# A vision tower on one core: new orders in attention, convolution and the pattern layer, recall joined with its norm, and a 40-rung selection

## The chip, the cores and the metric

The kernel runs on one core of a Trainium2 chip, in single precision. The metric is the device time of one execution in microseconds (us). The core's engines work side by side, each through its own queue of instructions: PE (TensorE) multiplies matrices, DVE (VectorE) works elementwise and on row selections, ACT (ScalarE) evaluates functions, POOL (GpSimd) helps, and SP issues most DMAs. They meet only at semaphores.

## The reference, cut to what matters

64 images of 176x208 become 144 tokens each (143 patches of 16x16 and one class token) of width D = 128. Then come four residual blocks, each behind a layer norm. What is computed in the parts that change:

```python
# L0 attention: 8 heads, linear in the sequence, inner layer norm, then a two-layer MLP
q, k = exp(clip(_ln(x) @ qw + qb)), exp(clip(_ln(x) @ kw + kb))
y = x[..., None] + _ln(einsum(q, cumsum(k (x) v)) / einsum(q, cumsum(k)))
out = relu(relu(y.reshape(B, L, D * H) @ w1 + b1) @ w2 + b2) + x
# L1 memory: convolution over 4 tokens, unit-length query, scan over the 64 images
xc = conv_general_dilated(x, conv_w, padding=[(3, 0)], groups=D) + conv_b
q = l2norm(xc @ q_w.T)
w1, w2 = w1 * alpha - 0.01 * eta, w2 * alpha - 0.01 * eta        # per image
o = q + gelu(q @ w1) @ w2
# L1 patterns: three activations, each cut to its largest values in a row
a = gelu(x @ input_patterns.T)            # 512 wide, the largest 64 stay
p = gelu(a_top @ process_input_weights.T) # 256 wide, the largest 128 stay
agg = softmax(p_top) @ process_values     # 64 wide
o = gelu(agg @ output_input_weights.T)    # 512 wide, the largest 64 stay
out = o_top @ output_patterns
```

(Names shortened. Between attention and memory stands a mixture of 8 experts, untouched by the change.)

## The kernel before

The hidden state stays on the chip as `hT`, 128 features by 64x144 tokens. The stages run one after the other: embedding, attention, experts, `convolve`, `gates`, `recall`, `renorm`, patterns. The order of each engine is written out by hand: every stage has one function per engine that issues the instructions of a step j in a fixed order, with waits on semaphores; a stage of several pipeline stages issues in one step parts that belong to different items (j, j-1, j-2). The helpers `both` and `three` unroll the ends of such a pipeline and put the middle in a loop of two steps. `PAIR` is two images (288 tokens), `QUAD` four (576).

- **Attention** (`attention`, lines 539 to 680 on PE) takes 32 pairs, one per cycle. PE's first MLP layer is `mlp1` (L547 to L549, three matmuls for each of 8 heads and 4 slices of w1) and its end on the plain input `mlp1_end` (L555 to L557), which waits for `xs_lo` from DVE. `mean` (L606) waits for a sum of heads by POOL (`zsum`). `scores` (L564) multiplies queries and keys, DVE masks them, and `head_inputs` (L578, L579) uses the masked scores. `center` (L646) subtracts the mean of a later pair.
- **`convolve`** takes 16 quads in three pipeline stages: centre, square and mean on PE and ACT; Ln and Exp on ACT for the inverse root; four taps on DVE; the query projection, its square, sum (L1299), Ln (L1264), Exp (L1265) and product (L1302). The centred values stay in PSUM until DVE has used them.
- **`recall`** takes the same quads: two scaled products on DVE, `hid` on PE, gelu (L1459) on ACT, two products, `out` on PE, two sums on DVE. **`renorm`** is a stage of its own after it: centre, Square (L1525), mean, Ln (L1529), Exp (L1531), product.
- **Patterns** take 24 chunks of 384 tokens, three tiles of 128 tokens, in windows j = -3 to 26; in window j DVE selects in PROC of chunk j, IN of chunk j+2 and OUT of chunk j-2. The middle windows are a loop of two. IN and OUT are found by `climb`: a threshold near the goal is computed from sign counts of ACT, then a ladder of 16 values below it is found from four quarters of the row. PROC is found by `select_proc`: `count` values are at or above a threshold, `togo = 128 - count` are still to be taken, and four rounds (MAX8, a mask, MATCH_REPLACE8, L2064 to L2072) over the whole row of 256 take them, so togo must lie in 0 to 32. Each selection writes a flag per tile into `far`; PE adds the flags over the partitions (L1902), DVE reads the sum, and a tile with a flag is selected again in full (`full`, L2137 to L2141, for PROC 16 rounds). ACT loads its tables twice a window, for exponentials and for gelu (L1974). At the end of its window PE turns the kept OUT rows of chunk j-3 (L1843) and multiplies them with the output patterns (L1851).

## Time and profile before

| what | us |
|---|---|
| median of 3 runs | 3451.04 (3449.67 to 3453.29) |
| profiled execution | 3454.85 |
| its span | 3452.7 |
| embedding, 0 to 126 | 126 |
| attention, 126 to 1310 | 1184 |
| experts, 1310 to 2093 | 783 |
| convolve, 2093 to 2237 | 144 |
| gates, 2237 to 2312 | 75 |
| recall, 2312 to 2390 | 78 |
| renorm, 2390 to 2490 | 100 |
| patterns, 2490 to the end | 963 |

Over the span PE is busy 2819.4 us (82%), DVE 2290.2 (66%), ACT 1831.4 (53%) and POOL 649.5 (19%). The granted clock of TensorE over the execution is 0.909 of full speed.

### The profile page before, as it was taken

The numbers are of one execution on the slowest core, as the hardware profiler recorded it, in microseconds if no ns is written. First come the engines' busy times: TensorE is split into PE (matmuls) and PEld (weight loads), VectorE is DVE, ScalarE is ACT, GpSimd is POOL, SyncE is SP. The second block draws the span as 40 slices with busy tenths as digits, with TensorE's granted clock in tenths as the row PEclk, the third lists the DMA queues.
The fourth block names the chain that finished last, engine by engine and source line by source line (L and its number), as shares of the span: only waits on it lengthen the run. The fifth ranks groups of instructions, "written<-read, shape, count | busy, mean of one in ns | idle before, by whom it ended". The sixth has DMA issues, their size and how long they took to land. (4 is left out here: it accounts for less than half of the span.)

```text
span 3452.7 us, 53842 instructions
## 1 busy us (share of the span) xinstructions
PE 2819.4 (82%) x15668; PEld 2375.0 (69%) x15668; DVE 2290.2 (66%) x7351; ACT 1831.4 (53%) x3923; POOL 649.5 (19%) x912
## 2 busy tenths in 40 slices
PE   8799999999999997999999996688555746676737
PEld 6478888888888886999999994365333535554535
DVE  4366666666666645666666665546178979999987
ACT  1255555555555544444444444442368757878745
POOL 0033343433333330000000000050011111211110
PEclk9899999999999998999999998898577868888868
DMA  8332323222222310000000000000000000000000
GB/s 312 102 80 59 75 57 74 62 69 68 63 74 58 76 32 38 1 0 0 0 0 0 0 0 6 0 0 0 14 1 3 6 5 5 8 5 7 5 5 12
DMA packets 99375, 119.53 MB, mean 35 GB/s; under 512 B 18409, under 2 KB 93425, under 8 KB 98866
## 3 DMA queue, kind: packets, MB, share of 16 engines
q1 hardware_dynamic: 98818, 117.36, 12.3%
q10 hardware_dynamic: 432, 0.85, 0.1%
q14 instruction: 90, 0.74, 0.1%
q8 instruction: 35, 0.57, 0.1%
HBM read 37.93 MB, written 4.72 MB: 12 GB/s over the span
## 5 line engine op out<-in xcount | busy, mean ns | idle before, releaser
L1005 ACT ACTIVATE moe_gel<-banks,moe_up_b 128x384 f32<-128x384 f32 x384 | 220.5, 581 | 365.7 <-PE banks L924 365.4
L1061 DVE SCALAR_TENSOR_TENSOR moe_hid<-banks,moe_up_b,moe_gel 128x384 f32<-128x384 f32 x384 | 235.0, 617 | 211.0 <-ACT moe_gel L1005 211.0
L547 PE MATMUL banks<-att_u_hi,att_m_lo 128*128 128x288 f32 x1024 | 320.9, 313 | 0.0
L548 PE MATMUL banks<-att_u_hi,att_m_hi 128*128 128x288 f32 x1024 | 303.0, 296 | 0.0
L549 PE MATMUL banks<-att_u_lo,att_m_hi 128*128 128x288 f32 x1024 | 302.6, 295 | 0.0
L932 PE MATMUL banks<-moe_w_down,moe_hid 128*128 128x128 f32 x2304 | 290.2, 276 | 1.2
L932 PEld LDWEIGHTS banks<-moe_w_down,moe_hid 128*128 128x128 f32 x2304 | 282.4, 191 | 5.7 <-issue 5.0
L922 PE MATMUL banks<-moe_x_hi,moe_w_lo 128*128 128x384 f32 x768 | 280.8, 366 | 4.3 <-POOL moe_x_lo L905 2.8
L924 PE MATMUL banks<-moe_x_hi,moe_w_hi 128*128 128x384 f32 x768 | 258.5, 337 | 0.0
L923 PE MATMUL banks<-moe_x_lo,moe_w_hi 128*128 128x384 f32 x768 | 258.2, 336 | 0.0
L496 POOL TENSOR_TENSOR att_zs<-att_z 128x576 f32<-128x576 f32 x128 | 201.3, 1593 | 199.0 <-ACT att_z L705 130.5
L1851 PE MATMUL banks<-pat_w_out,pat_outT 128*128 128x128 f32 x576 | 115.7, 365 | 125.5 <-ACT pat_outT L1966 125.5
L839 DVE TENSOR_TENSOR att_u_lo<-banks,att_u_hi 128x432 fp32r<-128x432 f32 (+1 forms) x192 | 105.9, 557 | 139.4 <-ACT att_u_hi L745 139.4
L547 PEld LDWEIGHTS banks<-att_u_hi,att_m_lo 128*128 128x128 f32 x1024 | 193.7, 189 | 4.2
L1851 PEld LDWEIGHTS banks<-pat_w_out,pat_outT 128*128 128x128 f32 x576 | 104.6, 272 | 133.3 <-ACT pat_outT L1966 133.1
L548 PEld LDWEIGHTS banks<-att_u_hi,att_m_hi 128*128 128x128 f32 x1024 | 193.9, 189 | 3.5
L549 PEld LDWEIGHTS banks<-att_u_lo,att_m_hi 128*128 128x128 f32 x1024 | 193.7, 189 | 0.0
L1075 DVE SCALAR_TENSOR_TENSOR moe_acc<-banks,moe_tokw,moe_acc 128x128 f32<-128x128 f32 x504 | 145.8, 345 | 34.1 <-PE banks L932 18.8
L578 PE MATMUL banks<-att_scores,att_xtok 128*128 128x432 f32 (+1 forms) x384 | 164.8, 516 | 0.0
L905 POOL TENSOR_TENSOR moe_x_lo<-moe_xn,moe_x_hi 128x384 fp32r<-128x384 f32 x24 | 25.0, 1040 | 725.5 <-ACT moe_x_hi L1038 725.5
L1821 PE MATMUL banks<-pat_w_proc,pat_keptT 128*128 128x256 f32 x576 | 149.9, 406 | 12.5 <-ACT pat_keptT L1918 12.5
L922 PEld LDWEIGHTS banks<-moe_x_hi,moe_w_lo 128*128 128x128 f32 x768 | 145.3, 189 | 21.0 <-DVE moe_hid L1061 11.4
(346 smaller groups left out, 7531.1 us busy)
## 6 DMA issues: line engine op xcount, KB each, us to landing
x<-in_x SPq DMA_DIRECT2D x32, 858.0 KB, 4.6
att_kk<-att_k_hi SPq DMA_DIRECT2D x256, 72.0 KB, 2.1
att_kk<-att_k_lo SPq DMA_DIRECT2D x256, 72.0 KB, 2.1
att_qq<-att_q_hi SPq DMA_DIRECT2D x256, 72.0 KB, 2.1
att_qq<-att_q_lo SPq DMA_DIRECT2D x256, 72.0 KB, 2.1
out_tokens<-pat_final SPq DMA_DIRECT2D x24, 192.0 KB, 2.1
fold_w<-in_att_w SPq DMA_DIRECT2D x1, 2048.0 KB, 17.1
moe_w_up<-in_moe_up SPq DMA_DIRECT2D x1, 2048.0 KB
```

The lines of the kernel that those rows point to most:

```text
L496: add = lambda out, a, b: nc.gpsimd.tensor_tensor(out, a, b, ALU.add)
L547: mm(out, w["m_lo"][:, m], u_hi[:, of_head(h)], start=h == 0, stop=False)
L548: mm(out, w["m_hi"][:, m], u_hi[:, of_head(h)], start=False, stop=False)
L549: last = mm(out, w["m_hi"][:, m], u_lo[:, of_head(h)], start=False, stop=False)
L578: mm(out, tok, sc[img][:, h0 * L:h1 * L], start=True, stop=False)
L922: mm(out, w_lo[:, cut], x_hi[par][:, :], start=True, stop=False)
L923: mm(out, w_hi[:, cut], x_lo[par][:, :], start=False, stop=False)
L924: last = mm(out, w_hi[:, cut], x_hi[par][:, :], start=False, stop=True)
L932: last = mm(bank[4 + e % 2][:, t * P:(t + 1) * P], hid[e % 2][:, c * CHUNK + t * P:c * CHUNK + (t + 1) * P], w_down[:, (2 * e + c) * D:(2 ...
L1005: f(gel[c][:, :], bank[2 * c][:, 0:CHUNK], ACT.Gelu_apprx_sigmoid, bias=up_b[:, 4 * e + c:4 * e + c + 1]).then_inc(s["gelu"], 1)
L1061: v.scalar_tensor_tensor(out=hid[e % 2][:, c * CHUNK:(c + 1) * CHUNK], in0=bank[2 * c + 1][:, 0:CHUNK], scalar=up_b1[:, m:m + 1], in1=gel[ ...
L1851: mm(out, outT[t][:, m * P:(m + 1) * P], w_out[:, m * D:(m + 1) * D], start=m == 0, stop=False)
```

## The change

1. Attention, PE: two heads of slice 1 of `mlp1` come ahead of `mean`, with their own wait for z; `center` and the first `head_inputs` come ahead of `mlp1_end`.
2. `convolve` becomes five pipeline stages under a new helper `lagged`, which unrolls LEAD steps and loops over pairs of the rest. ACT copies the centred values into SBUF; `square`, `rstd` and the query's PSUM banks are doubled, and both means go through one bank, `SUMS`.
3. `renorm` goes; its work stands in `recall` as stages j-2, j-3 and j-4. `hid` and the norm's mean share the bank `FIRST`, and ACT loads a table twice a step.
4. Patterns: PROC takes `spread`, the activation plus a ramp of 2^-126 (1 to 2) that POOL adds (it makes equal values differ), and a ladder of 40 rungs: the values below the threshold are split into 8 combs (each takes every 8th column), MAX8 of each gives 64 candidates, and five MAX8 with four MATCH_REPLACE8 between them over those 64 give the rungs. The flag now compares each comb's eighth value, and the rung below the last taken one, with the cut. `togo` of `climb` is computed later. PE turns the OUT rows at the head of the window and sums them before `process(2)` and `first`, ACT copies them early, and the third sign count of OUT moves to the next window.

```diff
                     if e:
+                        pe.wait_ge(s["z_out"], 8 * c + 8)
+                        mlp1(1, range(0, 2))
                         pe.wait_ge(s["zsum"], c + 1)
                         mm(bank[4][:, 0:PAIR], core.meanh, zs1[:, :], start=True, stop=True).then_inc(s["mean"], 1)
-                        mlp1(1)
+                        mlp1(1, range(2, HEADS))
                     if b:
...
-                        pe.wait_ge(s["xs_lo"], c + 1)
-                        for f in range(4):
-                            mlp1_end(f)
...
-                        for i in range(6):
+                        head_inputs(1 - par, 0)
+                    if e:
+                        pe.wait_ge(s["xs_lo"], c + 1)
+                        for f in range(4):
+                            mlp1_end(f)
+                    if b:
+                        for i in range(1, 6):
                             if e and i >= 3:
...
+def lagged(eng, last, lead, step):
+
+    for j in range(lead):
+        step(j, j % 2)
+    n = (NQUAD - lead) // 2
+    with eng.Fori(0, n) as t:
+        step(t * 2 + lead, lead % 2)
+        step(t * 2 + lead + 1, 1 - lead % 2)
+    for j in range(lead + 2 * n, last + 1):
+        step(j, j % 2)
+
...
+                    b, c, d = j - 1, j - 3, j - 4
+                    if there(b):
+                        pe.wait_ge(s["sq"], b + 1)
+                        at_least(pe, s["bounded"], d)
+                        project(core, SUMS, core.mean, half_of(square[1 - par])).then_inc(s["ssq"], 1)
+                    if there(j):
+                        at_least(pe, s["xc"], j)
+                        project(core, CH, core.center, half_of(hT, j)).then_inc(s["ch"], 1)
+                    if there(d):
+                        pe.wait_ge(s["qsq"], d + 1)
+                        if there(b):
+                            pe.wait_ge(s["lnv"], b + 1)
+                        else:
+                            pe.wait_ge(s["bounded"], d)
+                        project(core, SUMS, core.mean, half_of(qsq)).then_inc(s["qss"], 1)
+                    if there(c):
+                        pe.wait_ge(s["x"], c + 1)
+                        at_least(pe, s["qn"], c - 1)
+                        project(core, Q[1 - par], res["w"][:, 0:P], half_of(res["x"], c)).then_inc(s["q"], 1)
+
+                lagged(pe, LAST, LEAD, step)
...
+                    b, d, e = j - 1, j - 4, j - 5
+                    if there(d):
+                        act.wait_ge(s["q"], d + 1)
+                        at_least(act, s["qss"], d)
+                        f(heads(qsq[:, :], 2), halves(Q[par]), ACT.Square).then_inc(s["qsq"], 1)
+                    if there(b):
+                        act.wait_ge(s["ssq"], b + 1)
+                        at_least(act, s["rstd"], b)
+                        f(heads(lnv[:, :], 2), halves(SUMS), ACT.Ln, bias=core.eps).then_inc(s["lnv"], 1)
...
+                        at_least(act, s["xn"], j - 1)
+                        nc.scalar.copy(heads(centred[par][:, :], 2), halves(CH)).then_inc(s["xc"], 1)
...
+                    b, c, d = j - 1, j - 2, j - 3
+                    if there(j):
                         pe.wait_ge(s["q"], j + 1)
                         at_least(pe, s["gelu"], j)
...
+                        at_least(pe, s["lnv"], j - 3)
+                        shifted(FIRST, w(0), qd, qs).then_inc(s["hid"], 1)
+                    if there(b):
+                        pe.wait_ge(s["g"], b + 1)
+                        at_least(pe, s["o"], b)
+                        shifted(OUT, w(1), gd, gs).then_inc(s["out"], 1)
+                    if there(c):
+                        pe.wait_ge(s["stored"], c + 1)
+                        at_least(pe, s["xn"], c - 1)
+                        project(core, CH[par], core.center, half_of(hT, c)).then_inc(s["ch"], 1)
+                    if there(d):
+                        pe.wait_ge(s["sq"], d + 1)
+                        if there(j):
+                            pe.wait_ge(s["gelu"], j + 1)
+                        else:
+                            pe.wait_ge(s["lnv"], d)
+                        project(core, FIRST, core.mean, half_of(square[1 - par])).then_inc(s["ssq"], 1)
+
+                lagged(pe, LAST, LEAD, step)
 
...
+                    if there(j):
+                        nc.scalar.preload_act_table_set("gelu_and_others")
                         act.wait_ge(s["hid"], j + 1)
                         at_least(act, s["g"], j - 1)
-                        nc.scalar.activation(heads(g[par][:, :], 2), halves(dbl[0]), ACT.Gelu).then_inc(s["gelu"], 1)
-
-                both(act, NQUAD, step)
+                        f(heads(g[par][:, :], 2), halves(FIRST), ACT.Gelu).then_inc(s["gelu"], 1)
+                    if there(c):
+                        act.wait_ge(s["ch"], c + 1)
+                        at_least(act, s["ssq"], c - 1)
+                        f(heads(square[par][:, :], 2), halves(CH[par]), ACT.Square).then_inc(s["sq"], 1)
+                    if there(d):
+                        nc.scalar.preload_act_table_set("natural_log_exp_and_others")
+                        act.wait_ge(s["ssq"], d + 1)
+                        at_least(act, s["rstd"], d)
+                        f(heads(lnv[:, :], 2), halves(FIRST), ACT.Ln, bias=core.eps).then_inc(s["lnv"], 1)
+                        act.wait_ge(s["lnv"], d + 1)
+                        at_least(act, s["xn"], d)
+                        f(rstd[:, :], lnv[:, :], ACT.Exp, scale=-0.5).then_inc(s["rstd"], 1)
...
-SEL_PROC = TopK(NPROC, K_PROC, 117, (0.8,), rounds=4, floor=1e-30)
+SEL_PROC = TopK(NPROC, K_PROC, 117, (0.8,), floor=1e-30)
...
+                        tt(heads(spread[odd][:, :], NT), heads(act_proc[odd][:, :], NT), over(core.ramp, NT), ALU.add
+                           ).then_inc(s["spread"], 1)
...
+                        counted = chain.mark(v.tensor_scalar(below[t][:, NPROC:2 * NPROC], src(t), rung(t, 0, 1), None, ALU.is_ge,
                                                              ALU.add, accum_out=count[:, t:t + 1]))
+                    for t in range(NT):
+                        masked_.append(chain.mark(v.scalar_tensor_tensor(
+                            out=below[t][:, 0:NPROC], in0=src(t), scalar=rung(t, 0, 1), in1=src(t),
+                            op0=ALU.is_lt, op1=ALU.mult)))
...
+                        chain.after(masked_[t])
+                        comb = below[t][:, 0:NPROC].rearrange("p (n q) -> p q n", q=COMBS)
+                        for q in range(COMBS):
+                            last = v.max(cand_proc[t][:, 8 * q:8 * q + 8], comb[:, q])
+                        combed.append(chain.mark(last))
...
+                    ready, from_ = combed, [cand_proc[t][:, 0:8 * COMBS] for t in range(NT)]
+                    for r in range(PROC_STEPS // 8):
                         found, cut = [], []
                         for t in range(NT):
-                            chain.after(replaced[t])
-                            found.append(chain.mark(v.max(top[t][:, :], mark(t))))
-                        for t in range(NT):
-                            chain.after(found[t])
-                            cut.append(chain.mark(v.scalar_tensor_tensor(
-                                out=masked[t][:, :], in0=rank[t][:, 8 * r:8 * r + 8], scalar=-2.0 * TAKEN,
-                                in1=top[t][:, :], op0=ALU.mult, op1=ALU.min)))
-                        for t in range(NT):
-                            chain.after(cut[t])
-                            replaced[t] = chain.mark(v.match_replace(mark(t), masked[t][:, :], mark(t), TAKEN))
-                    return replaced[-1]
...
+                        chain.after(found[t])
+                        v.scalar_tensor_tensor(out=stage_proc[t][:, 0:PROC_STEPS], in0=core.iota48[:, 0:PROC_STEPS],
+                                               scalar=togo[:, t:t + 1], in1=rung(t, 0, PROC_STEPS),
+                                               op0=ALU.is_equal, op1=ALU.mult, accum_out=star_proc[:, t:t + 1])
+                        starred.append(chain.mark(v.scalar_tensor_tensor(
+                            out=stage_proc[t][:, PROC_STEPS:], in0=core.iota48[:, 0:PROC_STEPS], scalar=togo[:, t:t + 1],
+                            in1=rung(t, 1, PROC_STEPS + 1), op0=ALU.is_equal, op1=ALU.mult,
+                            accum_out=cand_proc[t][:, 8 * COMBS + 7:8 * COMBS + 8])))
+                    for t in range(NT):
+                        chain.after(starred[t])
+                        eighths = cand_proc[t][:, :].rearrange("p (q e) -> p q e", e=8)[:, :, 7]
+                        checked = chain.mark(v.tensor_scalar(checks_proc[t][:, :], eighths, star_proc[:, t:t + 1], None,
+                                                             ALU.is_ge, ALU.add, accum_out=far[:, PROC + t:PROC + t + 1]))
+                    return checked
...
-                    chain.after(counted)
+                    dve.wait_ge(signed, goal)
+                    chain.link(v.tensor_scalar(togo_[:, :], sign_sums[:, 2 * NT:3 * NT], -0.5,
+                                               float(sel.k - sel.width // 2), ALU.mult, ALU.add))
...
+                    if real(z):
+                        turn_out(0)
+                        turn_out(1)
                     if real(p):
                         turn_kept(0)
                         turn_kept(1)
+                    if real(z):
+                        turn_out(2)
                     if real(o):
                         pe.wait_ge(s["probT"], o + 1)
                         for t in range(NT):
...
+                    if real(z):
+                        pe.wait_ge(s["hs"], z + 1)
+                        pe.wait_ge(s["outT"], NT * z + 3)
+                        for t in range(NT):
+                            finished = finish(t)
+                        finished.then_inc(s["fin"], 1)
...
-                    if real(z):
-                        pe.wait_ge(s["hs"], z + 1)
-                        at_least(pe, s["final"], z)
-                        turn_out(0)
-                        turn_out(1)
-                        finish(0)
-                        turn_out(2)
-                        finish(1)
-                        finish(2).then_inc(s["fin"], 1)
...
-                    if real(p):
-                        copy_kept(0)
-                        copy_kept(1)
+                    for t in range(2):
+                        if real(z):
+                            copy_out(t)
+                        if real(p):
+                            copy_kept(t)
...
+                    if real(z):
+                        copy_out(2)
+                    if real(j - 2):
+                        sign_out(2, j - 2, par)
```

What the patterns' PE queue holds, from the projection of the process layer on (before), and from the head of the window on (after); `prob` is the softmax, `kept_out` and `outT` the OUT rows of chunk j-3, `keptT` the IN rows, `xs` the chunk's input.

```order
L1821 MATMUL banks<-pat_w_proc,pat_keptT 128x256 x4
L1881 MATMUL banks<-pat_w_ow,pat_aggT 128x512 x3
L1821 MATMUL banks<-pat_w_proc,pat_keptT 128x256 x4
L1831 MATMUL banks<-pat_w_in,pat_xs 128x512 x3
L1843 MATMUL banks<-const,pat_kept_out 128x128 x4
L1843 MATMUL banks<-const,pat_kept_out 128x128 x4
L1851 MATMUL banks<-pat_w_out,pat_outT 128x128 x4
L1852 MATMUL banks<-const,pat_hs 128x128
L1843 MATMUL banks<-const,pat_kept_out 128x128 x4
L1851 MATMUL banks<-pat_w_out,pat_outT 128x128 x4
L1851 MATMUL banks<-pat_w_out,pat_outT 128x128 x4
L1902 MATMUL banks<-pat_far,const 1x9
```

```order
L1886 MATMUL banks<-const,pat_prob 128x128 x6
L1870 MATMUL banks<-const,pat_kept_out 128x128 x4
L1870 MATMUL banks<-const,pat_kept_out 128x128 x4
L1833 MATMUL banks<-const,pat_kept_in 128x128 x4
L1833 MATMUL banks<-const,pat_kept_in 128x128 x4
L1870 MATMUL banks<-const,pat_kept_out 128x128 x4
L1901 MATMUL banks<-pat_probT,pat_w_val 64x128 x6
L1849 MATMUL banks<-pat_w_proc,pat_keptT 128x256 x4
L1911 MATMUL banks<-pat_w_ow,pat_aggT 128x512 x3
L1877 MATMUL banks<-pat_w_out,pat_outT 128x128 x4
L1849 MATMUL banks<-pat_w_proc,pat_keptT 128x256 x4
L1859 MATMUL banks<-pat_w_in,pat_xs 128x512 x3
```

The turns of `kept_out` and the sums L1851 (now L1877) stood behind the input layer's matmuls (L1831, now L1859) and stand ahead of them now; the row with the flags, L1902, still closes the window.

The end of a cycle in attention on PE, before and then after; `u` is the normalized head value, `xs` the plain input, `scores` the masked scores of the next pair.

```order
L548 MATMUL banks<-att_u_hi,att_m_hi 128x288
L549 MATMUL banks<-att_u_lo,att_m_hi 128x288
L555 MATMUL banks<-att_xs_hi,att_x_lo 128x288
L556 MATMUL banks<-att_xs_hi,att_x_hi 128x288
L557 MATMUL banks<-att_xs_lo,att_x_hi 128x288
L646 MATMUL banks<-hT,const 128x288
L578 MATMUL banks<-att_scores,att_xtok 128x432
L579 MATMUL banks<-att_scores,att_xtok 128x3x16
```

```order
L551 MATMUL banks<-att_u_hi,att_m_hi 128x288
L552 MATMUL banks<-att_u_lo,att_m_hi 128x288
L648 MATMUL banks<-hT,const 128x288
L581 MATMUL banks<-att_scores,att_xtok 128x432
L582 MATMUL banks<-att_scores,att_xtok 128x3x16
L558 MATMUL banks<-att_xs_hi,att_x_lo 128x288
L559 MATMUL banks<-att_xs_hi,att_x_hi 128x288
L560 MATMUL banks<-att_xs_lo,att_x_hi 128x288
```

The centre and the first pair of `scores` matmuls went past the twelve of L555 to L557 (now L558 to L560).

## Rows read from the trace of the kernel before

**Rows 1.** Stretches: bounds, length, busy PE PEld DVE ACT POOL, PEclk, DMA.

```profile
126.00:1310.00 1184.00, 1070.12 (x6592) 929.24 (x6592) 724.00 (x1120) 637.82 (x1313) 425.90 (x352) 0.98 0.27 67
2093.00:2237.00 144.00, 87.43 (x256) 54.27 (x256) 83.26 (x111) 65.74 (x97) 0.48 (x1) 0.84 0.01 3
2312.00:2390.00 78.00, 68.38 (x258) 48.76 (x259) 66.99 (x97) 10.98 (x17) 0.00 (x0) 0.97 0.00 0
2390.00:2490.00 100.00, 62.10 (x127) 37.21 (x125) 11.53 (x16) 33.86 (x49) 0.00 (x0) 0.56 0.00 0
2490.00:3452.00 962.00, 582.64 (x2648) 445.14 (x2648) 828.01 (x4385) 688.77 (x1801) 150.01 (x493) 0.79 0.02 7
```

**Rows 2.** Waits, 200 to 1200: who waited, for whom; us, times, longest.

```profile
PE banks L555 <- DVE att_xs_lo L830: 35.7, 29, 1.2
...
PE banks L606 <- POOL att_zs L496: 18.7, 28, 0.8
```

**Rows 3.** Timeline, one attention cycle: start us, us, engine line operation [idle before].

```profile
726.92 0.97 PEld L564 LDWEIGHTS banks<-att_qq,att_kk 128*128 128x128 f32 x8 [0.47 <-DVE att_scores L782]
```

**Rows 4.** Same cycle, PE alone, behind its last wait.

```profile
734.82 0.65 PE L646 MATMUL banks<-hT,const 128*128 x2
...
736.18 0.96 PE L578 MATMUL banks<-att_scores,att_xtok 128*128 128x432 f32 x2
```

**Rows 5.** Timeline, one convolution step, DVE and ACT.

```profile
2155.42 0.75 DVE L1299 TENSOR_SCALAR conv_qss<-banks 128x576 f32<-128x576 f32 x1
2156.20 0.68 ACT L1264 ACTIVATE conv_lnq<-conv_qss 128x576 f32<-128x576 f32 x1 [1.93 <-DVE conv_qss L1299]
...
2157.81 0.76 DVE L1302 TENSOR_TENSOR q<-banks,conv_rnorm 128x576 f32 x1 [1.64 <-ACT conv_rnorm L1265]
```

**Rows 6.** Timeline, norm: PE and ACT.

```profile
2422.91 2.12 PE L1174 MATMUL banks<-renorm_square,const 128*128 128x288 f32 x4
...
2425.07 0.74 ACT L1529 ACTIVATE renorm_lnv<-banks,const 128x576 f32<-128x576 f32 x1 [1.19 <-PE banks L1174]
```

**Rows 7.** Timeline of DVE, one pattern window.

```profile
2704.68 0.48 DVE L2042 TENSOR_SCALAR_CACHE_REDUCE pat_left_proc<-pat_act_proc,pat_thr_proc 128x256 f32<-128x256 f32 x1 [0.15 <-issue]
...
2717.44 0.16 DVE L2080 TENSOR_SCALAR pat_togo_in<-pat_signs_in 128x3 f32<-128x3 f32 x1
...
2721.82 0.37 DVE L2093 MAX8 pat_ladder_in<-pat_cand_in 128x8 f32<-128x32 f32 x3
2722.10 0.08 DVE L2096 MATCH_VALUE_LOAD pat_left_in<-pat_ladder_in,pat_cand_in 128x8 f32 x1
```

**Rows 8.** Timeline of DVE around the first redo.

```profile
2773.86 0.29 DVE L2137 COPY pat_below<-pat_act_proc 128x256 f32 x1 [0.27 <-issue]
...
2805.01 0.06 DVE L2225 MEMSET pat_carrier<- 128x1 f32 x1 [8.38 <-issue]
```

**Rows 9.** Timeline of ACT, start of a turn of the loop.

```profile
3054.33 0.20 ACT L1971 ACTIVATE pat_neg_best<-pat_best 128x3 f32<-128x3 f32 x1 [3.24 <-DVE pat_best L2213]
3054.55 1.28 ACT L1974 ACT_TABLE_LOAD   x1
```

**Rows 10.** The same, one window and one turn on.

```profile
3087.68 0.20 ACT L1971 ACTIVATE pat_neg_best<-pat_best 128x3 f32<-128x3 f32 x1 [0.22 <-DVE pat_best L2213]
...
3124.96 0.20 ACT L1971 ACTIVATE pat_neg_best<-pat_best 128x3 f32<-128x3 f32 x1 [3.87 <-DVE pat_best L2213]
```

**Rows 11.** Timeline of PE in that turn: the output sums.

```profile
3082.91 1.16 PE L1851 MATMUL banks<-pat_w_out,pat_outT 128*128 128x128 f32 x8 [0.40 <-ACT pat_outT L1966]
```

**Rows 12.** Groups by form, DVE: busy us, mean ns; idle before.

```profile
L816 DVE TENSOR_TENSOR att_ksum<-att_qk,att_ksum 128x288 f32<-128x288 f32 x64 | 97.0, 1555 | 1.1
...
L853 DVE TENSOR_TENSOR att_xn<-banks,att_rstd 128x288 f32<-128x288 f32 x32 | 14.6, 457 | 8.1 <-ACT att_rstd L752 7.5
...
L2213 DVE TENSOR_REDUCE pat_best<-pat_act_proc 128x3 f32<-128x768 f32 x24 | 22.1, 921 | 0.0
...
L342 DVE TENSOR_REDUCE fold_sum<-fold_w 128x512 f32<-128x4096 f32 x1 | 7.2, 7202 | 0.0
...
L2140 DVE MAX8 pat_top<-pat_below 128x8 f32<-128x256 f32 x32 | 13.7, 428 | 12.5 <-DVE pat_below L2141 12.1 <-DVE pat_below L2137 0.4
```

373 lines of the change are left out of this document (152 added, 221 removed).

## The prediction

> **What bounds the kernel now.** I read the page's busy times first, then a table by stretches cut where one stage ends [rows 1], then inside each stretch the waits and the timeline. The reader should see five stretches with five limits. Attention (1184 us) is bound by PE: 1070.1 us busy at a clock of 0.98. Convolve (144 us, 9 us for each of 16 quads) has PE at 87.4, DVE at 83.3 and ACT at 65.7: nobody is full, a chain through all three sets the step. Recall (78 us) is PE's, 68.4 us busy. The norm (100 us) is a pure chain again: PE 62.1 at a clock of 0.56, DVE 11.5, ACT 33.9. In the patterns (962 us) DVE is busy 828.0 and ACT 688.8; the gap of DVE there is mostly its own issuing around loop turns and two windows that are twice as long as the others. Span and profiled execution differ by 2.15 us; the median of the runs is 3.8 us below the profiled execution. I add up against the latter.
>
> **Attention, PE's order.** In 1000 us PE waits 35.7 us in 29 cycles for `xs_lo`, 1.23 in each, and 18.7 in 28 for `zsum`, 0.67 in each [rows 2]. The change puts `center` and the first `head_inputs` before the first of these waits. In the cycle shown these take from 734.82 to 736.18, so 1.36 us [rows 4], and neither needs `xs_lo`: the cover is longer than the wait by 0.13 us, so the wait goes. No DMA is moved. The masks that `head_inputs` needs are awaited ahead of it as before. Gain 1.23 x 31 cycles with both parts = 38 us. The second edit gives PE 6 matmuls ahead of the mean, about 0.8 us by the 0.13 us at which they follow one another, more than the 0.67 us wait. But the same cycle shows PE waiting 0.47 us for DVE's masks when it loads for `scores` [rows 3], so PE is tied to DVE here already and comes early to a wait that DVE ends. I give this edit nothing, its bounds being 0 and 0.67 x 31 = 21 us. Term: -38, between -25 (a third of the gain reappears at the masks) and -59.
>
> **Convolve.** The new loop's longest circle runs through the one bank for both means: DVE's `bounded` frees it, PE puts the next mean there, ACT's Ln reads it, and only then may PE sum the query's squares, whose result `bounded` reads. From `bounded` to the start of its Ln is 0.78 us, to the start of its product 2.39 us [rows 5]. Per step: 0.8 until PE can sum, then PE to Ln 2.16 us at half clock [rows 6], which is about 1.25 at full; Ln 0.7, the query's Ln 0.7, Exp 0.9, product and the taps behind it 2.3 before the next `bounded`. That is 6.7 at full clock, 7.6 at half clock, where the old step in the loop is 8.0. ACT's extra copy, 16 of about 0.65 us, lies in ACT's idle half. I take 7.1: 0.9 x 16 = -14, between +5 (the two added pipeline steps at the end cost more than the loop gives) and -25.
>
> **Recall with the norm.** PE's work in a step is 68.4/16 = 4.3 us for `hid` and `out`, plus the norm's 62.1/16 = 3.9 at clock 0.56, which is 2.2 at 0.97 [rows 1]: 6.5 in all. ACT's is four passes of about 0.7 [rows 5, 6] and two table loads of 1.28 [rows 9]: 5.4. The circle is longer than both: `hid` and the norm's mean share a bank, so the next `hid` waits for Ln. `out` ends 4.3 after `hid` starts, the centre lasts 1.1, Square 0.65, the table load 1.28, Ln 0.74: 8.0; with the hand-overs and a clock that sags while PE waits, 8.4. Before, a quad cost 4.4 + 6.2 = 10.6 in its two loops. Gain 2.2 x 16 = 35, less three more unrolled steps at the ends (about 3 x 3), plus the turn between the two blocks (5): -31, between -50 (a step of 7.2) and -5 (the clock at 0.56 throughout, a step of 10).
>
> **Patterns, the redo.** The trace has 32 MAX8 of the full selection [rows 12], which is two tiles of 16 rounds. The first runs from 2773.86 to 2805.01 [rows 8], 31.15 us in which DVE does nothing else. I worked the rule through in single precision for all 9216 rows of the reference's inputs. Exactly two rows need more than 32 values below the threshold, 33 and 34, in tiles 18 and 63, which are chunks 6 and 21; the trace has its two redos in those windows. With a limit of 39 none is left, and no comb has too many. So both redos go: 2 x 31.15 = 62, less 2 for what ACT had got ahead: -60.
>
> **Patterns, the selection.** From the count to the next selection DVE spends 2704.68 to 2717.44, 12.76 us [rows 7]. The new one, by its neighbours: three counts at 0.40 = 1.2; three masked copies at 0.33 = 1.0; 24 MAX8 over 32 values at 0.093 (three in 2721.82 to 2722.10) = 2.2; 15 MAX8 of 64 at about 0.125 = 1.9; 12 MATCH_REPLACE8 of 64 at about 0.19 = 2.25; six stages of 40 at 0.18 and three checks at 0.145 = 1.5; togo 0.15. Sum 10.2, so -2.55, and `togo` of both `climb`s now waits in line, +0.3: -2.25 a window. Two costs have no row of their own. (a) The combs read every 8th value. The nearest rows: a reduction over columns 2048 bytes apart takes 7202/4096 = 1.76 ns a value, one over neighbours 921/768 = 1.20 [rows 12]; at most +0.56 x 768 values = +0.43 a window, at least 0. I take 0, since the step between values is 32 bytes and not 2048. (b) POOL's new add over 768 columns, while DVE works. DVE's sum `att_ksum`, both inputs in SBUF and beside a busy POOL, takes 1555 ns for 288 columns; the product of the same size with one input in PSUM takes 457 [rows 12]. So 1.1 us more where they meet, and POOL's add is 2.7 times as long: 0 to 2.9 a window. I take 0.7, as most DVE instructions of that time are MAX8 with one input.
>
> The Trainium skill (SBUF — State Buffer, 🔬 SBUF: two separate sides) says that DVE with two SBUF inputs and a GpSimd operation that reads SBUF share a port pair as an exclusive lock, and that the loser is blocked for the whole instruction. The trace agrees with the direction: 1555 against 457 ns. By the rule a masked copy or a kept row that meets the add loses up to all of its length, and the add is met in every window: 2.9 instead of 0.7 us a window, the first rival below. The same page (Door 1: The DMA port swizzle) says that each access that crosses to a new 16-byte line pays a penalty; the combs do so at every value. It names no figure; with the 0.43 us a window of bound (a) the sum would be 10 us less of a gain, 3284.
>
> **Patterns, the order.** ACT's window is nearly as long as DVE's. In one turn of the loop `neg_best` comes at 3054.33, 3087.68 and 3124.96, each time right behind DVE's `best`: 33.35 and 37.28, 70.63 for two windows [rows 9, 10]. In the middle one ACT waited only 0.22 us, so ACT with PE needs 33.1; at the others it waited 3.24 and 3.87, where DVE sets the pace, with its issuing at the turn. After: DVE 33.35 - 2.25 = 31.1 and 37.28 - 2.25 = 35.03, with 2 x 0.7 for the add 67.55. On PE three output sums, about 1.3 us each (1.16 for eight matmuls and the last two behind them [rows 11]), now stand ahead of `process(2)` and `first`, whose results ACT's last gelus wait for: +3.9 on ACT's path. Behind these gelus ACT loses three copies (1.5), a sign count (2.1) and `final` (0.4): -4.0. So ACT with PE needs 33.0, 66 for two, and DVE stays the bound by 0.8 us a window. (70.63 - 67.55)/2 = 1.5 x 16 loop windows = -24; the windows before the loop give -4, and the tail, where the output turns no longer follow the last selection, -6. Together -34, between 0 (bound (b)) and -60 (no price for the add, and the last windows shorter by a whole selection). On PE the turns that moved ahead of `turn_kept` take 2 us of the head of its window, where PE has room (582.6 busy of 962). No DMA of the outputs waits longer than a window. 131 KB more of constants come by one DMA at the start, about 0.5 us.
>
> **Sum.** -38 - 14 - 31 - 60 - 34 = -177. 3454.9 - 177 = 3278 for the profiled execution, 3451 - 177 = 3274 for the median.
>
> **Rivals.**
> 1. The patterns gain nothing beyond the redo: POOL's add slows DVE by the 2.9 us of bound (b) in every window, more than the 2.25 that the new selection saves. For it: the 1555 ns [rows 12]. Against it: most of DVE's list there has one input in SBUF. The 0.8 us by which DVE leads ACT would hide nothing of it. Time 3274 + 34 = 3308.
> 2. More is won: the `zsum` wait too (-21) and convolve at 6.7 (-6), the combs and the add for nothing (-7). 3240. For it: the waits are real; against: the 0.47 us at the masks [rows 3].
> 3. The joint recall gains nothing, the clock falls to the norm's 0.56 and every matmul doubles. For it: PE would be busy 6.5 of 8.4 us, less than in recall. 3274 + 31 = 3305.
> 4. The redos stay, since the chip's gelu differs from mine: 3274 + 60 = 3334.
> 5. Slower: a storm of redos. 78% of the rows have their 128th value at zero or below, and a third of all values are exactly zero in my count. Only the ramp parts these. If the chip's gelu gives small negative numbers or ties beyond 2^-126, PROC raises its flag in every chunk: 24 x 31.15 = 748, 3274 + 748 = 4022. The kernel is slower than before from the sixth redone tile on (177/31.15 = 5.7). Against it: the old kernel's flags on the chip were exactly my two.
>
> **How the numbers follow.** Forecast 58%, rival 1 15%, 2 10%, 3 8%, 4 5%, 5 4%. The forecast's own range, from the bounds of the terms taken together, is 3245 to 3305. To hold 8 in 10 I go to 3215 below and 3335 above, which takes in rivals 1 to 4 and leaves out the tail of each and rival 5. Differences under 0.2% (7 us) can't be told from none. All cases but the last lie over 100 us below: faster 0.95, slower 0.04 (rival 5), same 0.01.
>
> **What would show it.** Attention: the `xs_lo` wait of PE under 0.2 us a cycle, and 36 us less in the stretch; a longer wait for masks means the gain was only moved. Convolve: `bounded` every 7.1 us. Recall: one step of 8.4 us, two table loads in it, no block behind it. Patterns: no MAX8 of the full selection; 10.2 us from the first count to `climb`; the masked copies at 0.33; two windows in 67.6 us. A MAX8 of a comb over 0.12 us, masked copies near 1 us, or DVE waiting for PE behind the output sums would make the prediction wrong, and any full selection would make it very wrong.

## The result, and the profile after

| what | before | after |
|---|---|---|
| median of 4 runs, us | 3450.83 | 3278.29 (3277.42 to 3280.73) |
| ratio, 95% interval | | 0.950 (0.948 to 0.952) |
| profiled execution, its span | 3454.85, 3452.7 | 3278.15, 3276.3 |
| embedding and attention, to the experts | 1310.5 | 1261.5 |
| experts | 782 | 782 |
| convolve | 146 | 122 |
| gates | 74 | 74 |
| recall and norm | 178.4 | 142.1 |
| patterns to the end | 961.9 | 894.7 |

The stages are cut at their first and last instruction. The forecast was 3274 and the measured median is 3278, but by stages two errors met: attention, convolve and recall gave more (49, 24 and 36 us where 38, 14 and 31 were forecast), the patterns less (67 where 94 were). In the profiles of the six kernels with an untouched attention the experts start between 1307.0 and 1310.5, and in the six with the new one between 1260.4 and 1264.7, so a stage's difference between two single profiles is good to some 3 us: 49 is the high end for attention, and the means of the six lie 46 apart.

The table by stretches of the kernel after; it answers to [rows 1] (bounds, length, busy PE PEld DVE ACT POOL with instructions, clock, DMA).

```profile
126.00:1262.00 1136.00, 1065.74 (x6592) 934.31 (x6592) 731.53 (x1121) 628.11 (x1313) 427.88 (x352) 0.98 0.28 70
2044.00:2165.00 121.00, 84.02 (x256) 50.50 (x256) 80.95 (x112) 71.95 (x113) 0.33 (x1) 0.88 0.01 4
2239.00:2382.00 143.00, 106.64 (x384) 76.23 (x384) 80.87 (x116) 85.02 (x97) 0.35 (x11) 0.92 0.00 0
2382.00:3276.00 894.00, 545.66 (x2648) 410.98 (x2648) 769.30 (x4925) 683.60 (x1801) 164.96 (x509) 0.79 0.03 8
```

PE has the same matmuls as before. In attention its busy time fills 94% of the stretch instead of 90%. The stretch of recall with its norm has a clock of 0.92, where the norm alone had 0.56. In the patterns nobody is full: DVE's share is 86% as before, ACT's rose from 72% to 76%.

**Attention**, PE's waits between 200 and 1160 us; it answers to [rows 2] (who waited, for whom; us, times, longest).

```profile
PE banks L567 <- DVE att_scores L790: 19.2, 28, 0.7
```

Both waits of [rows 2] are gone. One row has grown: the wait for the masks that DVE writes, 19.2 us, 0.69 a cycle, where it was 4.9 us in 8 cycles.

**Convolve**, one step (start us, us, engine, line, operation, idle before); it answers to [rows 5]. From `bounded` to `bounded` (DVE's L1343) it is 6.55 to 6.70 us in eleven of the fifteen steps, 7.75 in one, and 4 to 5 in the last three, where the pipeline runs empty.

```profile
2094.73 1.21 PE L1182 MATMUL banks<-conv_square,const 128*128 128x288 f32 x4 [0.92 <-DVE conv_qss L1343]
...
2095.97 0.74 ACT L1285 ACTIVATE conv_lnv<-banks,const 128x576 f32<-128x576 f32 x1 [1.47 <-PE banks L1182]
...
2098.23 0.76 DVE L1335 TENSOR_TENSOR q<-banks,conv_rnorm 128x576 f32 x1 [1.41 <-ACT conv_rnorm L1292]
...
2100.49 0.75 DVE L1343 TENSOR_SCALAR conv_qss<-banks 128x576 f32<-128x576 f32 x1
```

From PE's start to Ln it is 1.24 us at full clock, and from `bounded` (2093.83, 6.66 us ahead of 2100.49) to the query's product 4.40.

**Recall with the norm**, one step; it answers to [rows 6] for the Ln.

```profile
2300.62 0.65 ACT L1518 ACTIVATE recall_g<-banks 128x576 f32<-128x576 f32 x1 [0.36 <-PE banks L1480]
...
2303.53 0.65 ACT L1522 ACTIVATE recall_square<-banks 128x576 f32<-128x576 f32 x1 [2.26 <-PE banks L1182]
...
2304.20 1.28 ACT L1524 ACT_TABLE_LOAD   x1
...
2305.50 0.74 ACT L1527 ACTIVATE recall_lnv<-banks,const 128x576 f32<-128x576 f32 x1
...
2306.38 0.72 PE L1479 MATMUL banks<-recall_q_decay,mem_w 128*128 128x288 f32 x2 [1.99 <-ACT recall_lnv L1527]
...
2308.68 0.65 ACT L1518 ACTIVATE recall_g<-banks 128x576 f32<-128x576 f32 x1 [0.42 <-PE banks L1480]
```

From gelu to gelu it is 8.06. `hid` (L1479) starts 0.88 us behind Ln, as the shared bank wants it. The steps run 7.91 to 8.31 with one of 9.5 to 9.7 in four.

**Patterns, the selection**; it answers to [rows 7].

```profile
2902.30 0.48 DVE L2069 TENSOR_SCALAR_CACHE_REDUCE pat_below<-pat_spread,pat_ladder_proc 128x256 f32<-128x256 f32 x1 [1.66 <-POOL pat_ladder_proc L1783]
...
2904.77 2.89 DVE L2081 MAX8 pat_cand_proc<-pat_below 128x8 f32<-128x32 f32 x24
...
2913.32 1.41 DVE L2119 SCALAR_TENSOR_TENSOR pat_below<-pat_act_in,pat_ladder_in 128x512 f32<-128x512 f32 x2
```

It takes 11.02 us from the first count to the first masked copy of IN. Before, it took 12.76 to the `togo` that stood ahead of that copy, and 12.83 to the copy itself. No full selection is in the trace. The 24 MAX8 of the combs take 2.89 us, and each starts 0.117 behind the last.

**Patterns, the circle**. A window is taken here from one `neg_best` of ACT to the next. The windows of the loop last 34.7, 36.1, 35.1, 36.3 and 35.2 us in turn, 35.4 on average over its sixteen, where the two of [rows 9, 10] had 35.3. ACT in one of them, then PE in the same. The profile has two records for each of these single-precision matmuls, so that x12 stands for the six value matmuls of the program; "the twelve" are these records.

```profile
2948.04 0.19 ACT L1998 ACTIVATE pat_neg_best<-pat_best 128x3 f32<-128x3 f32 x1
...
2967.45 0.60 ACT L1959 ACTIVATE pat_act_in<-banks 128x512 f32<-128x512 f32 x1
...
2982.74 0.19 ACT L1998 ACTIVATE pat_neg_best<-pat_best 128x3 f32<-128x3 f32 x1
```

```profile
2951.58 2.82 PE L1901 MATMUL banks<-pat_probT,pat_w_val 128*64 128x128 f32 x12 [12.51 <-ACT pat_probT L2006]
...
2961.21 1.16 PE L1877 MATMUL banks<-pat_w_out,pat_outT 128*128 128x128 f32 x8
...
2964.44 0.39 PE L1878 MATMUL banks<-const,pat_hs 128*128 128x128 f32 x2
```

ACT's window is the whole 34.70 us. DVE's `best` was ready 23.9 us after its start (22.5 to 24.1 in the others), so ACT did not wait for DVE; in the kernel before, `best` came last in the windows of [rows 9, 10]. Now DVE is the one that waits, mostly for PE's flags (DVE's waits between 2593 and 3160 us):

```profile
DVE pat_redo L2242 <- PE banks L1929: 22.8, 11, 3.0
```

In the kernel before DVE had no wait for another engine over a like stretch of the loop (2841 to 3299 us), only its own issuing. The path is ACT's exponentials and copy (3.54), PE from 2951.58 on to the first result of the input layer (in at 2967.45), then ACT's sign counts. On PE the output sums lie in it from 2961.21 to 2964.66: 3.45 us. And the twelve of L1901 take 2.82 us behind an idle stretch of 12.5, at a granted clock of 0.50, the lower of its two levels. The same twelve in the kernel before (L1871), behind transposes of PE, at a granted clock of 1.00:

```profile
3057.89 1.52 PE L1871 MATMUL banks<-pat_probT,pat_w_val 128*64 128x128 f32 x12
```

The low level lasts into the matmuls behind them. The first `process` (the first row of L1849 in a window) takes 2.01 us in the window above and 3.42 in the next, of 36.1 us; in this stretch of the kernel before it takes 1.99:

```profile
2986.28 2.82 PE L1901 MATMUL banks<-pat_probT,pat_w_val 128*64 128x128 f32 x12 [9.77 <-ACT pat_probT L2006]
2989.03 3.42 PE L1849 MATMUL banks<-pat_w_proc,pat_keptT 128*128 128x256 f32 x8
```

### The profile page after: what moved, and what is told of

It is laid out like the page before. It is cut to its first block and busy times, and to the rows that moved or that the text cites. A ratio compares the mean times of both kernels' runs of the same rounds, so it can differ in the third digit from the quotient of the medians.

```text
span 3276.3 us, 54265 instructions
## 1 busy us (share of the span) xinstructions
PE 2750.2 (84%) x15668; PEld 2331.0 (71%) x15668; DVE 2238.3 (68%) x7895; ACT 1864.0 (57%) x3970; POOL 666.9 (20%) x936
## 5 line engine op out<-in xcount | busy, mean ns | idle before, releaser
L550 PE MATMUL banks<-att_u_hi,att_m_lo 128*128 128x288 f32 x1024 | 327.8, 320 | 2.4 <-DVE att_z L815 2.4
L1901 PE MATMUL banks<-pat_probT,pat_w_val 128*64 128x128 f32 x288 | 66.4, 419 | 257.0 <-ACT pat_probT L2006 257.0
L1901 PEld LDWEIGHTS banks<-pat_probT,pat_w_val 128*64 128x64 f32 x288 | 56.9, 222 | 262.8 <-ACT pat_probT L2006 262.8
L1849 PE MATMUL banks<-pat_w_proc,pat_keptT 128*128 128x256 f32 x576 | 159.7, 427 | 14.3 <-ACT pat_keptT L1945 14.3
L1083 DVE SCALAR_TENSOR_TENSOR moe_acc<-banks,moe_tokw,moe_acc 128x128 f32<-128x128 f32 x504 | 145.8, 345 | 34.1 <-PE banks L940 18.8
```

What stands on the lines that cost most here:

```text
L550: mm(out, w["m_lo"][:, m], u_hi[:, of_head(h)], start=h == 0, stop=False)
L1849: last = mm(PROC_AT[t], keptT[t][:, c * P:(c + 1) * P], w_proc[:, c * NPROC:(c + 1) * NPROC], start=c == 0, stop=c == NIN // P - 1)
```

## The experiments

**One half of the attention's order.** Edit of the kernel before:

```diff
-                        pe.wait_ge(s["xs_lo"], c + 1)
-                        for f in range(4):
-                            mlp1_end(f)
...
+                        head_inputs(1 - par, 0)
+                    if e:
+                        pe.wait_ge(s["xs_lo"], c + 1)
+                        for f in range(4):
+                            mlp1_end(f)
```

> The kernel before with one half of the attention's new order: center and the first head_inputs ahead of mlp1_end, the mean where it was. The attention stage was 49.0 us shorter in the profile after, where 38 were forecast. Theory (the waits add up): this half gives 1.23 us in 31 cycles, 38 us, so 3451 becomes 3413. Rival (one wait only moves to the masks when the other stays): 15 to 25 us, 3430.

Measured: 3409.54 against 3451.23, ratio 0.988 (0.986 to 0.990): -41.7 us. The theory holds; the rival is out. PE's waits in it between 200 and 1160 us:

```profile
PE banks L606 <- POOL att_zs L496: 18.1, 28, 0.8
PE banks L564 <- DVE att_scores L785: 6.2, 10, 0.6
```

`xs_lo` is not among them, and the wait for the masks (L564) is 6.2 us where it was 4.9.

**The other half.**

```diff
                     if e:
+                        pe.wait_ge(s["z_out"], 8 * c + 8)
+                        mlp1(1, range(0, 2))
                         pe.wait_ge(s["zsum"], c + 1)
...
-                        mlp1(1)
+                        mlp1(1, range(2, HEADS))
```

> The kernel before with the other half alone: two heads of slice 1 of mlp1 ahead of the mean. Theory: PE comes earlier to a wait that DVE's masks end, a third to a half of the 0.67 us a cycle is won, 8 to 11 us, 3441. Rival A, of the prediction: nothing, 3451. Rival B: all of it, 21 us, 3430.

Measured: 3448.6 against 3451.23, ratio 0.9993 (0.9984 to 1.0003), which is not told from no change. That is the prediction's "nothing", with at most 5.5 us in it. Its waits of PE say where the 18 us went:

```profile
PE banks L555 <- DVE att_xs_lo L832: 34.5, 28, 1.2
PE banks L564 <- DVE att_scores L784: 18.5, 27, 0.7
```

The wait for `zsum` is gone, the one for the masks is 18.5 us instead of 4.9. The sum of the two halves is 41.7 + 2.6 = 44.3, near the 46 by which the profiles' means differ.

**Convolve alone, and recall alone.** The new function in the kernel before, nothing else.

```diff
-    three(pe, NQUAD, step)
+    lagged(pe, LAST, LEAD, step)
```

> The kernel before with the new convolve alone. The stage was 24.2 us shorter in the profile after. Theory (the gain is the stage's own): -24 us, 3427. Rival (part of it is the clock that the stages around give): under -18 us.

Measured: 3425.72 against 3451.23, ratio 0.992 (0.990 to 0.994): -25.5 us. The gain is the stage's own.

```diff
         recall(core, res)
-        renorm(core, res)
```

> The kernel before with recall and norm joined and nothing else. The two stages together were 36.3 us shorter in the profile after. Theory: -36 us, 3415. Rival (the better convolve ahead of it and the patterns behind share in it): under -28 us.

Measured: 3415.53 against 3451.23, ratio 0.989 (0.988 to 0.991): -35.7 us. The theory again.

**The redos alone.** The kernel before, with a wider limit for the flag.

```diff
-                            else v.tensor_scalar(far[:, PROC:PROC + NT], off[:, :], 16.0 * sel.rounds ** 2 + 0.5, None,
+                            else v.tensor_scalar(far[:, PROC:PROC + NT], off[:, :], 16.0 * sel.rounds ** 2 + 400.5, None,
```

> The kernel before with the limit for togo raised from 32 to 41 and the four rounds kept, so that no tile is selected again; in two of 9216 rows one and two of the 128 values are missing. Theory: the two windows lose 33.5 and 31.5 us, -65 us, 3386. Rival (the redo's time was partly covered by other work): -50 us or less.

This kernel leaves out one value in one row and two in another. Measured: 3390.78 against 3452.15, ratio 0.983 (0.981 to 0.984): -61.4 us. The term of the prediction was 60.

**The selection alone**: the kernel before with the new selection, its ramp and the later `togo`, and the old orders of PE and ACT. Part of its edit:

```diff
-SEL_PROC = TopK(NPROC, K_PROC, 117, (0.8,), rounds=4, floor=1e-30)
+SEL_PROC = TopK(NPROC, K_PROC, 117, (0.8,), floor=1e-30)
...
+                    dve.wait_ge(s["spread"], j + 1)
...
+                        for q in range(COMBS):
+                            last = v.max(cand_proc[t][:, 8 * q:8 * q + 8], comb[:, q])
```

> The kernel before with the 40-rung selection, its ramp and the later togo, but with PE's and ACT's old orders in the patterns. In the profile after two windows of the loop took 71.0 us where 67.6 were forecast, while DVE waited for POOL's thresholds and PE's flags. Theory (the new orders of PE and ACT made their circle the bound, 34.7 us where it was 33.1): with the old orders the shorter selection shows, 33.3 + 35.1 = 68.4 for two windows, so 16 loop windows x 1.1 = 18 us beside the 65 us of the two redos: 3451 - 83 = 3368. Rival (POOL's add and the combs eat the saving on DVE): windows as before, 3384 to 3390.

Measured: 3379.78 against 3452.15, ratio 0.979 (0.977 to 0.981): -72.4 us, of which 61.4 are the redos. 11 us are left for the selection, between theory (18) and rival (0); the four runs of this kernel spread over 9 us (3375.65 to 3384.99), so the 11 is rough. DVE's `best` comes 32.9 to 34.6 us after the window's start, ahead of ACT's end at 34.4 to 36.0: DVE has really become shorter. But ACT's circle has become longer, 34.3 to 35.9 us where it was 33.1 to 34.2. PE in one of these windows:

```profile
3018.98 2.57 PE L1883 MATMUL banks<-pat_probT,pat_w_val 128*64 128x128 f32 x12 [2.94 <-ACT pat_probT L1991]
```

With DVE earlier, PE's transposes are earlier too, and it idles 2.94 us ahead of the twelve matmuls, which take 2.57 us here (2.82 in most, 2.06 in the shortest). In the kernel before they take 1.52 in six of the thirteen windows between the redos and 1.8 to 2.82 in the others. The first `process` takes 2.0 to 3.6 us here, where it took 1.99 in twelve of those thirteen. So part of the selection's gain went back through PE's clock, and this with PE's old order.

**The orders alone**, with the old selection.

```diff
+                    if real(z):
+                        turn_out(0)
+                        turn_out(1)
...
+                        for t in range(NT):
+                            finished = finish(t)
```

> The kernel before with PE's and ACT's new orders in the patterns and the old selection with its two redos. Theory (circle of ACT and PE 34.7 us, DVE 33.3 and 37.3): the first window of each turn gets longer, 34.7 to 36, the second stays: +0 to +12 us, 3451 to 3463. Rival (the orders were a gain that the new selection spoils): -10 us or more, 3441.

Measured: 3438.52 against 3452.15, ratio 0.9964 (0.9952 to 0.9975): -13.6 us, the rival's side. In the loop the theory was half right: the short windows did grow, from 33.3 to 34.1 us before to 34.0 to 35.5 us here, but the long ones did not stay: 36.4 to 37.4 us before, 35.1 to 35.7 here. Two take 70.1 us where they took 70.4. The rest it did not see: the first four windows are 3.4 us shorter together, and the window of the first redo with its neighbour 91.7 us instead of 100.3. That ACT with PE has more ready while DVE redoes would explain this last gain; it is not shown. It exists only at a redo (and not at the second one, 58.5 against 58.9 us). That is part of why the parts don't add up: 61.4 + 11.0 + 13.6 = 86.0 apart, but 172.5 - 44.3 - 25.5 - 35.7 = 67.0 together. 8.6 of the 19 us between them are this window and its neighbour. The rest would be the selection's saving, which turns into slack of DVE where ACT with PE sets the pace; this is argued, no run parts it.

This run also parts the orders from the clock. In the loop DVE has no wait for another engine, as before, and PE goes from the transposes straight to the twelve:

```profile
3040.36 0.60 PE L1848 MATMUL banks<-const,pat_kept_out 128*128 128x128 f32 x4
3040.89 1.52 PE L1879 MATMUL banks<-pat_probT,pat_w_val 128*64 128x128 f32 x12
```

They take 1.52 to 1.55 us in all of its windows from the first redo to the second, and the first `process` 1.99. Ahead of the first redo, where `best` is ready 23.0 to 24.5 us into the window, they take 2.82 in this kernel too. So PE's new order alone does not lower the clock; it falls where DVE is done early.

**The output sums late.** The kernel after, with the sums behind the flags and ACT's copy of the result ahead of its last count (the copy's move is not shown below).

```diff
-                        for t in range(NT):
-                            finished = finish(t)
-                        finished.then_inc(s["fin"], 1)
                     if real(p):
                         process(2)
...
                         mm(FLAGS_AT, core.ones[:, 0:1], far[:, :], start=True, stop=True).then_inc(s["flags"], 1)
+                        for t in range(NT):
+                            finished = finish(t)
+                        finished.then_inc(s["fin"], 1)
```

> The kernel after with one thing changed: PE sums the output rows behind the flags' matmul at the end of its window, and ACT copies the result ahead of its last sign count, where it waited 0.91 us. Theory (the sums of 3.4 us ahead of process(2) and first lie on the circle): the circle falls from 34.7 to 31.3 us, DVE bounds again with 31.8 and 35.3: two windows 67.6 instead of 71.0, 24 x 1.7 = -40 us, 3238. Rival (low clock or POOL's port is what costs): -10 us or less, 3268 or more.

Measured: 3242.12, ratio 0.939 (0.937 to 0.941) to the kernel before, 36 us under the kernel after. With the sums off the circle two windows take 67.4 us on average over the loop (68.3 over its last twelve) instead of 70.9. What sets the pace now closes through DVE again: DVE has no wait for another engine between 2754 and 3129 us, and ACT waits at the copy for the sums, which stand behind DVE's flags.

```profile
2956.71 0.48 ACT L2049 COPY pat_final<-banks 128x384 f32<-128x384 f32 x1 [3.88 <-PE banks L1878]
...
2959.22 0.19 ACT L1998 ACTIVATE pat_neg_best<-pat_best 128x3 f32<-128x3 f32 x1
```

The clock shows here too. The same twelve in two neighbouring windows, at granted clocks of 1.00 and 0.50:

```profile
2894.31 1.52 PE L1901 MATMUL banks<-pat_probT,pat_w_val 128*64 128x128 f32 x12 [2.33 <-ACT pat_probT L2006]
...
2927.77 2.82 PE L1901 MATMUL banks<-pat_probT,pat_w_val 128*64 128x128 f32 x12 [2.73 <-ACT pat_probT L2006]
```

In the second half of the loop short windows of 33.5 us, with 1.52, alternate with long ones of 34.8 to 35.1, with 2.82; the one long window with 1.52 took 34.5, so here the clock is worth some 0.4 us.

And POOL's add shows on DVE. DVE, then POOL, in one window:

```profile
2905.43 0.23 DVE L2145 SCALAR_TENSOR_TENSOR pat_stage_in<-const,pat_togo_in,pat_ladder_in 128x16 f32<-128x16 f32 x1
...
2905.58 1.81 DVE L2142 SCALAR_TENSOR_TENSOR pat_stage_in<-const,pat_togo_in,pat_ladder_in 128x16 f32<-128x16 f32 x1
...
2907.33 0.23 DVE L2145 SCALAR_TENSOR_TENSOR pat_stage_in<-const,pat_togo_in,pat_ladder_in 128x16 f32<-128x16 f32 x1
```

```profile
2905.55 1.82 POOL L1798 TENSOR_TENSOR pat_spread<-pat_act_proc,const 128x768 f32<-128x768 f32 x1
```

Of six `stage` steps of 16 columns five take 0.23 us each; the third, with `const` and the ladder as inputs, begins 0.03 us behind the add and takes 1.81, to the add's end. In another window a `togo` of 3 columns takes 1.32 us; MAX8 and MATCH_REPLACE8, with one input, keep their usual duration under the add (MAX8 over 128 columns 276 to 278 ns on average, 271 to 273 elsewhere). The extra time is not a rate but the rest of the add. The Trainium skill says just that (SBUF — State Buffer, 🔬 SBUF: two separate sides): an exclusive lock, held for the whole instruction, with the loser fully blocked; here 1.81 us for a step of 0.23, whose two inputs lie in SBUF.

**PE kept at work ahead of the value matmuls.** The kernel after, with 14 matmuls whose results nobody reads.

```diff
+                    if real(o) and real(j):
+                        pe.wait_ge(s["neg_best"], j + 1)
+                        for n in range(14):
+                            mm(AGG_AT[:, 0:P], w_val[:, 0:DPV], core.ident, start=True, stop=True)
                     if real(o):
                         pe.wait_ge(s["probT"], o + 1)
```

> The kernel after with 14 matmuls more of 128 columns on PE, whose results nobody reads, started when ACT has read best, just ahead of the value matmuls (L1901). In the kernel after PE idles 12 us there and L1901 takes 2.82 us for its twelve; in the kernel before PE turned prob and the kept rows right ahead, and the same twelve took 1.53. Theory (the granted clock has fallen, and this is 1.3 us of the circle of ACT and PE): L1901 near 1.5 and process(0) near 1.9, windows 34.7 become 33.3, some 20 windows: 3278 - 26 = 3252. Rival (the bank or the operands make it slow): L1901 stays at 2.8 us, 3278 or a little more.

Measured: 3271.85 (3271.43 to 3272.30), ratio 0.9475 (0.946 to 0.949) to the kernel before: -6.4 us against the kernel after, whose runs start at 3277.42, where -26 were expected.

```profile
2946.63 6.20 PE L1899 MATMUL banks<-const,pat_w_val 128*64 128x128 f32 x28 [9.20 <-ACT pat_neg_best L2002]
2952.66 1.48 PE L1905 MATMUL banks<-pat_probT,pat_w_val 128*64 128x128 f32 x12
```

The mechanism is there: behind them the twelve matmuls take 1.48 us instead of 2.82, and the first `process` 1.99 in every window, so neither the bank nor the operands made them slow. But the 14 (28 records) run at a granted clock of 0.50 from end to end and take 6.20, past the moment when `probT` is ready, so the twelve start 1.3 to 2.7 us late. What is won is paid for; that fewer would win is not shown.

**Combs of neighbours.** `late`, with 32 neighbouring columns in a comb; it leaves out PROC's flags.

```diff
-comb = below[t][:, 0:NPROC].rearrange("p (n q) -> p q n", q=COMBS)
+comb = below[t][:, 0:NPROC].rearrange("p (q n) -> p q n", q=COMBS)
```

> late (3242) with combs of 32 neighbouring columns in place of every 8th, and PROC's flags not written, since neighbours fill a comb too often: 3986 of 9216 rows by the count in single precision; the selection of those rows is not the reference's. DVE bounds the windows here. MAX8 of a comb followed the next in 0.117 us, MAX8 of 32 neighbours of the ladder in 0.093. Theory (the stride of 32 bytes costs 0.024 us each): 24 x 0.024 = 0.58 us a window, 24 windows, 3242 - 14 = 3228. Rival (the length of the list or the source costs it): no change, 3242.

Measured: 3220.36, ratio 0.932 (0.931 to 0.934) to the kernel before, -21.8 us against `late`. The comb's MAX8 in `late` and here (busy us, mean ns of one):

```profile
L2081 DVE MAX8 pat_cand_proc<-pat_below 128x8 f32<-128x32 f32 x576 | 69.3, 195 | 0.0
```

```profile
L2081 DVE MAX8 pat_cand_proc<-pat_below 128x8 f32<-128x32 f32 x576 | 55.6, 170 | 0.0
```

One follows the other in 0.093 us instead of 0.117, so the stride costs 0.57 us a window and 14 us in all. The other 8 us are not measured apart, but the rows point at the lock: from the masked copies of IN to those of OUT DVE takes 6.9 us in every window that has both here, and 7.5 to 8.6 in twelve windows of `late`; 8 `togo` steps are over 0.5 us in `late`, 3 here. With DVE that much earlier, most adds fall on one-input MAX8. Neighbours can't be used as they are: by the count in the expectation they fill a comb in 3986 rows.

**Without the add.** `late`, with DVE on the activations themselves; it leaves out POOL's add, the ramp and PROC's flags.

```diff
-src = lambda t: of(spread[par], t, NPROC)
+src = lambda t: of(act_proc[par], t, NPROC)
```

> late (3242) without POOL's add: DVE selects from the activations themselves and PROC's flags aren't written, so equal values at the cut are all kept. In late the softmax product of DVE takes up to 2.03 us where it meets the add, which itself takes 2.03, instead of 0.48. Theory (a DVE instruction with two inputs in SBUF waits for the whole add): 1.0 to 1.5 us a window on DVE, 3242 - 24 to 36 = 3210. Rival (POOL has other work in the same places, or ACT bounds next): under 10 us, 3235.

Measured: 3219.04, ratio 0.932 (0.931 to 0.934), -23.1 us against `late`. From the masked copies of IN to those of OUT DVE takes 6.9 us in every window, where `late` has 7.5 to 8.6 in twelve; no softmax step is over 0.5 us. So in `late`, where DVE is the bound, the add costs about 1 us a window.

**Without the ramp.** The kernel after, selecting from the activations, with its flags.

> The kernel after without the ramp but with its flags: equal values at the cut raise them in nearly every row. The prediction priced this case with one redone tile a chunk, 24 x 31.15, 4022 us. Theory: all three tiles of a chunk are redone, 72 redos; 16 rounds of MAX8 and MATCH_REPLACE8 at 256 columns, some 24 us each and the issuing 8 a chunk: 3278 + 72 x 24 + 24 x 8 = 5200 us. Rival (flags only in some chunks): the priced 4022.

Measured: 5049.2 us (one run). The full selection in its trace:

```profile
L2174 DVE MAX8 pat_top<-pat_below 128x8 f32<-128x256 f32 x1152 | 492.8, 428 | 445.9 <-DVE pat_below L2175 431.0 <-DVE pat_below L2171 14.9
```

1152 / 16 = 72: every tile was redone, at (5049 - 3278) / 72 = 24.6 us each. Without the ramp equal values at the cut raise the flag in every tile, so the ramp is what keeps this kernel fast.

## Why the prediction was right, and where its steps were off

1. Attention: the `xs_lo` term (38) measured 41.7. The cover of 1.36 us was enough. The term of nothing for `zsum` was right, and for the reason given: the time went to the masks.
2. Convolve: 25.5 instead of 14. The step was put between 6.7 and 7.6 us and is 6.66, the end at full clock: the granted clock is 0.88 in the stage instead of 0.84. The loop and the steps ahead of it give 15 us (twelve steps of 6.74 on average, where they took 7.99). The other 10 come from the last three steps, 13.9 us together instead of 23.7, which the sum did not have; it feared a loss at the end.
3. Recall: a step of 8.4 was forecast and is 8.4 on average. Measured 35.7 against 31. The ends were put at a cost of 9 us, and some 5 of these did not come; no run parts them further.
4. The redos: 61.4 against 60, and in the two tiles that were counted. The rules worked through on the reference's own rows told this better than any row of the trace could.
5. The selection: it takes 11.02 us of DVE instead of 10.2. 0.57 of it is the stride, which bound (a) had at 0.43 at most and the sum at nothing; this bound was too low. The Trainium skill's rule on 16-byte lines (SBUF — State Buffer, Door 1: The DMA port swizzle) pointed the right way: 0.117 against 0.093 us.
6. The add: 0.7 was taken, as a rate from the groups of [rows 12]. The lock isn't a rate. It cost about 1 us a window in `late`. In the kernel after six softmax steps take 2.03 us instead of 0.48 under it; that this costs no time follows from `best` being ready 11 us early, and was not measured.
7. The step that failed is "So ACT with PE needs 33.0 ... and DVE stays the bound". ACT with PE needs 34.7 to 36.3, and DVE waits. The term that the sum left out is PE's clock. Of a window in which ACT waits for nothing of DVE, take away the twelve value matmuls and the first `process` behind them:

| kernel, window from | window | the twelve | first `process` | the rest |
|---|---|---|---|---|
| before, 3054.33 (less ACT's wait of 0.22) | 33.13 | 1.52 | 1.99 | 29.62 |
| before, 2983.84 | 34.13 | 2.52 | 1.99 | 29.62 |
| `select`, 2980.76 | 34.65 | 2.07 | 3.08 | 29.50 |
| after, 2948.04 | 34.69 | 2.82 | 2.01 | 29.86 |
| after, 3053.98 | 36.32 | 2.82 | 3.64 | 29.86 |

The rest hardly moved: the sums (3.9 forecast, 3.45 on the chip) and ACT's new wait of 0.82 for POOL's threshold stand against the 4.0 that left the tail. At full clock the circle would be 29.86 + 1.52 + 1.99 = 33.4, an estimate from these rows, near the forecast 33.0. The clock adds 1.3 us in the shortest window and 2.9 in the longest. It falls because DVE is done early: PE makes its transposes at once and then idles 9.8 to 12.5 us until ACT's `probT`. The kernel before had some of this already. `select` has it with the old orders and an idle stretch of 3 us, `orders` with the new orders and the old selection does not have it, and `warm` takes it away and pays for it elsewhere.

Set beside `noredo`, one profile each, the patterns of the kernel after won 3.3 us up to the loop (4 forecast) and 6.4 behind it (6 forecast), and lost 4.6 in the loop, where 24 were to be won. So of the 34 us for the patterns beyond the redos about 6 came (67.0 - 61.4), which is rival 1 in size and not in cause: not POOL's lock on DVE but a longer circle of ACT and PE. The total was met by luck: points 1 to 3 gave 22.5 us more than forecast, and the patterns 27 less. Rival 3 is out, the clock of recall with its norm is 0.92; of rival 2 the end of convolve came, `zsum` did not. Rival 5 was priced at one redone tile a chunk; the chip redoes all three, 5049 us and not 4022.

A better version came out: `late`, 3242 us. In it ACT still waits some 4 us for the sums ahead of its last count; the copy behind that count was not tried.

## What to carry to other kernels

Where the circles of two engines lie within a microsecond of each other, shortening one hands the pace to the other, so price that other with its critical matmuls at the lower clock before counting the gain. An engine that gets slack also lets PE do its work early and then idle: ask what PE does right before its critical matmuls once the other engine no longer comes last. When a total comes out right, look at it stage by stage; here two errors of over 20 us met. And a data-dependent slow path is worth counting from the inputs first; here it was a third of the whole gain.
